# Gated recurrence: the scan's input product on GpSimd, small carry passes in three-operand form, the floor pass ahead of the table passes

## The diff under test

- `inputs(s)`, the product of the damped values `rv` and the gains `q` that becomes the scan's input, is issued by GpSimd instead of VectorE, with the same shapes (128x512, float32). GpSimd's loop does nothing else.
- VectorE waits for that product before it overwrites `rv` (one buffer, next unit) and `q` (two buffers, two units later).
- `carry_new` and `carry` use scalar_tensor_tensor with a factor of 1.0 instead of tensor_tensor.
- `exponents(s)` goes before the chunk work of a group's first step, followed there by `floors(s)`; the six table passes then go before the state scan. In the other steps `floors` stays where it was.

```diff
@@ gpsimd
+                def inputs(s):
+                    G = s // NG
+                    pool.wait_ge(s_rv, s + 1)
+                    pool.wait_ge(s_ez, s + 1)
+                    if G >= 2:
+
+                        pool.wait_ge(s_mix, (2 * G - 3) * NG + s % NG + 1)
+                        pool.wait_ge(s_new, (G - 1) * CPB)
+                    nc.gpsimd.tensor_tensor(st[:, G % 2, :, s % NG, 1:SLOTS], chunks(rv[:]), chunks(q[:, s % 2]),
+                                            ALU.mult).then_inc(s_wt, 1)
+
+                for s in range(US):
+                    inputs(s)
@@ vector, clamp
+                    if s >= 2:
+                        dve.wait_ge(s_wt, s - 1)
                     nc.vector.scalar_tensor_tensor(out=q[:, par], in0=e[:, par, 0], scalar=2.0, in1=e[:, par, 0],
@@ vector, damped_values
+                    if s:
+                        dve.wait_ge(s_wt, s)
                     nc.vector.scalar_tensor_tensor(out=chunks(rv[:]), in0=cum[:, s % 2, :, 1:SLOTS], scalar=1.0,
...
-                def inputs(s):
-                    G = s // NG
-                    dve.wait_ge(s_rv, s + 1)
-                    dve.wait_ge(s_ez, s + 1)
-                    if G >= 2:
-
-                        dve.wait_ge(s_mix, (2 * G - 3) * NG + s % NG + 1)
-                    nc.vector.tensor_tensor(st[:, G % 2, :, s % NG, 1:SLOTS], chunks(rv[:]), chunks(q[:, s % 2]),
-                                            ALU.mult).then_inc(s_wt, 1)
@@ carry_new
-                    nc.vector.tensor_tensor(new[:], wn[:, c], st[:, G % 2, c, :, CHUNK], ALU.mult).then_inc(s_new, 1)
+                    nc.vector.scalar_tensor_tensor(out=new[:], in0=wn[:, c], scalar=1.0, in1=st[:, G % 2, c, :, CHUNK],
+                                                   op0=ALU.mult, op1=ALU.mult).then_inc(s_new, 1)
@@ carry
-                        nc.vector.tensor_tensor(st[:, G1 % 2, c1, :, 0], old[:], new[:], ALU.add).then_inc(s_inc, 1)
+                        nc.vector.scalar_tensor_tensor(out=st[:, G1 % 2, c1, :, 0], in0=old[:], scalar=1.0, in1=new[:],
+                                                       op0=ALU.mult, op1=ALU.add).then_inc(s_inc, 1)
@@ the loop of VectorE
-                    if 1 <= s <= US:
-                        inputs(s - 1)
                     if chunk and c:
                         carry(old_group, c)
+                    if s < US:
+                        exponents(s)
+                        if g == 0:
+                            floors(s)
                     if chunk and not c:
+                        chunk_tables(old_group)
                         recur(old_group, c)
-                        chunk_tables(old_group)
                         carry_old(old_group, c)
                         carry_new(old_group, c)
                         carry(old_group, c)
-                    if s < US:
-                        exponents(s)
...
-                    if s < US:
+                    if s < US and g:
                         floors(s)
```

## What the kernel has to compute

```python
a, i = sigmoid(a_proj + decay_bias), sigmoid(i_proj)
input_signal = sqrt(maximum(1.0 - a * a, 1e-08)) * (i * v)
...
cum_log = cumsum(log(maximum(dc, 1e-10)), axis=2)      # within chunks of 64 positions
cum_decay = exp(cum_log)
weighted = vc / maximum(cum_decay, 1e-10)
intra_state = cum_decay * cumsum(weighted, axis=2)
...
incoming_state = incoming_cum_decay * incoming_cum_weighted
states = intra_state + cum_decay * incoming_state
...
return h @ W_mix + b_mix
```

## The kernel as it stood

| | |
|---|---|
| time, median of 3 | 3255.5 us |
| the profiled execution, its own time | 3247.25 us |
| its span | 3245.5 us |
| PE busy | 3092.3 us (95%) |
| DVE busy | 1922.0 us (59%) |
| ACT busy | 1688.5 us (52%) |
| POOL busy | 705.0 us (22%) |

### Profiler output for the unedited kernel

The page is one execution under the profiler, slowest core; times in us unless marked ns, Lnnn a source line. Parts: engine busy times, 40 slices in busy tenths (PEclk is TensorE's granted clock), DMA queues, the critical chain, the costliest instruction groups (busy, mean ns, idle before and its releaser), DMA issues. The chain is left out here.

```text
span 3245.5 us, 46431 instructions
## 1 busy us (share of the span) xinstructions
PE 3092.3 (95%) x15196; PEld 1796.2 (55%) x15197; DVE 1922.0 (59%) x4751; ACT 1688.5 (52%) x3775; POOL 705.0 (22%) x847
## 2 busy tenths in 40 slices
PE   8899998998999999999998999999999999998999
PEld 4455555655666663333333666665555666666555
DVE  6999996452111136666664777776332777776342
ACT  5666662221222225666664888885221777776221
POOL 1000001652000024555533222221001111112111
PEclk9999999999999999999999999999999999999999
DMA  9900003103111120011101000000001000000000
GB/s 332 302 1 1 1 1 138 51 33 108 45 45 45 45 90 22 25 29 30 30 17 42 9 11 10 11 7 32 1 1 35 8 10 11 8 9 5 13 13 26
DMA packets 114253, 134.08 MB, mean 41 GB/s; under 512 B 14478, under 2 KB 100342, under 8 KB 113786
## 3 DMA queue, kind: packets, MB, share of 16 engines
q1 hardware_dynamic: 106042, 109.54, 10.4%
q0 software_dynamic: 7872, 21.77, 2.1%
q10 hardware_dynamic: 128, 0.10, 0.0%
HBM read 60.30 MB, written 60.83 MB: 37 GB/s over the span
## 5 line engine op out<-in xcount | busy, mean ns | idle before, releaser
L1801 DVE CUSTOM_DVE_ANT_0 sb_win_masked<-ps_win_pss,sb_win_around 128x384 f32<-128x384 f32 (+1 forms) x512 | 256.4, 538 | 178.2 <-PE ps_win_pss L1929 178.1
L2237 ACT ACTIVATE sb_loc_pr<-ps_loc_psw,sb_loc_nb,sb_loc_sc 128x256 f32<-128x256 f32 x512 | 281.2, 568 | 137.8 <-DVE sb_loc_nb L2382 137.8
L2464 PE MATMUL ps_loc_psa<-sb_stk_w,sb_loc_hT 128*128 128x512 f32 x768 | 348.1, 603 | 2.7 <-ACT sb_loc_hT L2204 2.7
L1929 PE MATMUL ps_win_pss<-sb_win_kT,sb_win_q 32*128 32x384 f32 (+1 forms) x1024 | 231.9, 524 | 36.1 <-DVE sb_win_qtok L1801 34.2
L1663 ACT ACTIVATE sb_win_pT<-ps_win_pst 128x512 f32<-128x512 f32 x368 | 199.8, 595 | 126.3 <-PE ps_win_pst L1940 124.6
L2464 PEld LDWEIGHTS ps_loc_psa<-sb_stk_w,sb_loc_hT 128*128 128x128 f32 x768 | 141.2, 190 | 177.6 <-issue 177.6
L2695 ACT ACTIVATE sb_mlp_gl<-ps_mlp_ps,sb_stk_col 128x512 f32<-128x512 f32 x96 | 65.9, 687 | 332.8 <-PE ps_mlp_ps L2787 332.8
L749 PE MATMUL ps_rec_psp<-sb_rec_hT,sb_rec_w 128*128 128x512 f32 x512 | 232.6, 598 | 0.8 <-DVE sb_keep_modf L504 0.8
L2741 DVE SCALAR_TENSOR_TENSOR sb_mlp_hid<-ps_mlp_ps,sb_stk_col,sb_mlp_gl 128x512 f32<-128x512 f32 (+1 forms) x112 | 75.1, 672 | 244.7 <-ACT sb_mlp_gl L2695 244.5
L1940 PE MATMUL ps_win_pst<-sb_win_qm,sb_win_kT 32*128 32x512 f32 x736 | 213.1, 652 | 1.5 <-ACT sb_win_pT L1663 0.8
L1352 DVE TENSOR_TENSOR sb_exp_hid<-ps_exp_ps,sb_exp_act_f 128x512 f32<-128x512 f32 x71 | 49.1, 692 | 278.6 <-PE ps_exp_ps L1386 278.6
(11 more groups left out here) (356 smaller groups left out, 6662.8 us busy)
## 6 DMA issues: line engine op xcount, KB each, us to landing
sorted_tokens<-sb_rec_blank SPq DMA_DIRECT2D x9, 4224.0 KB, 30.2
sb_exp_rows<-sorted_tokens SPq DMA_DIRECT2D x71, 128.0 KB, 2.0
expert_results<-sb_exp_res SPq DMA_DIRECT2D x71, 128.0 KB, 1.7
sb_moe_w_in<-in_L_ffn_w_in_eDF SPq DMA_DIRECT2D x8, 512.0 KB, 10.6
sb_moe_w_sw<-in_L_ffn_w_swiglu_eDF SPq DMA_DIRECT2D x8, 512.0 KB, 10.7
sb_exp_w_out<-in_L_ffn_w_out_eFD POOLq DMA_DIRECT2D x8, 512.0 KB, 8.8
sb_stk_angles<-in_angles SPq DMA_DIRECT2D x32, 128.0 KB, 3.8
sb_stk_xs_b<-sb_stk_y SPq DMA_DIRECT2D x64, 63.5 KB
```

The costliest lines, as they stand in the source:

```text
L1801: nc.vector.tensor_tensor_reduce(masked[:, pair % 2, j, 0:keys], pss[:, (n + j) % PLAIN, 0:keys], around[:, first:first + keys], 1.0, -3e3 ...
L1929: nc.tensor.matmul(pss[:, n % PLAIN, 0:len(keys) * P], q[rows, u % RINGS, g], kT[rows, keys[0]:keys[-1] + 1].rearrange("p a n -> p (a n)") ...
L2237: e = nc.scalar.activation(pr[:, hf, h], psw[:, hf, h // 2, h % 2 * 256:h % 2 * 256 + 256], ACT.Exp, scale=sc8[:, b, hh:hh + 1], bias=nb[: ...
L2464: t = nc.tensor.matmul(psa[:, c], hT[:, b, k, 1 - k:P + 1 - k], w[:, k, c * 512:(c + 1) * 512], start=(k == 0), stop=(k == KD - 1))
```

## On the chip

The edit cost 0.92% of the run time.

| | before | after |
|---|---|---|
| time, median | 3254.9 us (4 runs) | 3283.4 us (4 runs, 3282.5 to 3287.0) |
| span of the profiled execution | 3245.5 us | 3281.5 us |
| PE, DVE, ACT, POOL busy | 3092.3, 1922.0, 1688.5, 705.0 us | 3110.5, 1944.8, 1687.7, 788.8 us |

The ratio is 1.0092 (95% interval 1.0081 to 1.0104): the change made the kernel 28 us slower, where 15 us less had been forecast. The two profiled executions lie 36 us apart because that of before was one of the quicker ones (3247.25 us against a median of 3254.9), so the loss is read from the medians and from the recurrence itself.

The account below looks back on a forecast made before the run. VectorE and a nearly full TensorE were taken to bound the recurrence: of 41.6 us off VectorE, TensorE's idle time allowed about 20 us, and three quarters of that, 15 us, gave 3240.5 us, range 3232 to 3254 us.

Parts of the forecast that it names:

- Takes one pass of 693 ns per unit off VectorE, 41.6 us: Recurrence: moving the product frees VectorE of 693 ns per unit, some 41 us if VectorE alone were the limit.
- The way to the other side: Recurrence: GpSimd and VectorE hinder each other at memory; 0.9 us lost per unit gives about 3268 us; slower: chance 0.10.
- The price of 1274 ns on GpSimd: Recurrence's moved product: it takes 1274 ns on GpSimd, by a pass of the same size elsewhere.
- The new wait should rarely bite: Recurrence, after the damped values: VectorE has about 2.2 us of other passes before it needs the old gains free.
- About 20 us is the ceiling: Recurrence: time shrinks only until TensorE has no idle time left, so about 20 us at most can go.
- the discount to 15 us: Recurrence: two nearly full engines waiting in turns don't reach the ceiling, so three quarters of it, 15 us, was taken.
- The small passes in three-operand form and the new order remove nothing: Recurrence: the small passes' three-operand form and the new order of a group's first step remove nothing.

## Review

### Why the prediction was wrong

**The main cause.** The product on GpSimd reads SBUF for 1.27 us per unit, and in that time VectorE got through no pass with two inputs in SBUF; the passes that follow the product's start are such passes. The 128x8 carry pass, the last of the three that carry a chunk's end on, was held for about 1.02 us in 48 of its 62 executions and went from 168 to 961 ns in the mean, 49 us in all; the floor pass, the second of the two 128x512 passes on the gains, gained 10 us. That stands against 41.6 us of products saved. With GpSimd's product replaced by fills, which read nothing, the same kernel took 3233.4 us instead of 3283.4. With an unused product added to the kernel before, for which nothing waited, it took 3299.2 us; with an unused fill, 3254.3 us. The Trainium skill (SBUF — State Buffer, Who interferes with whom) says that a VectorE instruction with two SBUF inputs contends with a GpSimd instruction that reads SBUF, and not with one that only writes. The runs here agree: the product stretches a two-input pass to 1.19 us, the fill leaves it at 0.17 us.

**"Takes one pass of 693 ns per unit off VectorE, 41.6 us".** This step failed. The prediction took the product's time off VectorE and put nothing on the other side of the sum, as if the two engines ran beside each other. The runs showed some 59 us of stretched passes in its place. The relief was sized too high as well: in a step with a carry, the stretch of VectorE's work around the product took 1.41 us before and 0.96 us with fills in the product's place, so 0.45 us came back and not 0.69. With the hold of 1.02 us it takes 1.98 us, 0.57 us more than before. The recurrence ended 24.9 us later.

**The way to the other side.** It was named, passes stretched beside the product, with 3268 us at an assumed 0.9 us of loss per unit, and given a chance of 0.10. It is what happened, with a stretch of 1.02 us in the carry pass. Its price was low by 15 us: it assumed 0.9 us where 1.02 us were lost in a step with a carry, and a relief of 0.69 us where 0.45 came back. The chance was the larger mistake, and the trace of before could have raised it. The price of 1274 ns on GpSimd was taken from the local stack without a look at its neighbours; VectorE's and GpSimd's timelines there are:

```profile
1800.23 0.69 DVE L2336 TENSOR_TENSOR sb_loc_t<-ps_loc_psa,sb_loc_tc 128x512 f32<-128x512 f32 x1 [0.36 <-PE ps_loc_psa L2464]
1800.84 0.75 DVE L2340 TENSOR_TENSOR sb_loc_t<-ps_loc_psa,sb_loc_ts 128x256 f32<-128x256 f32 x2
1801.62 0.69 DVE L2345 TENSOR_TENSOR sb_loc_t<-sb_loc_t 128x512 f32<-128x512 f32 x1
```

```profile
1799.96 1.28 POOL L2150 TENSOR_TENSOR sb_loc_t<-sb_loc_t 128x512 f32<-128x512 f32 x1 [3.93 <-DVE sb_loc_t L2328]
```

There the two do overlap without harm, and each VectorE pass under the product reads PSUM; the first with both inputs in SBUF begins after the product's end at 1801.24. In the recurrence's unit steps the one pass that reads PSUM is that on the damped values, and the product can't start before it has ended, as it multiplies what this pass writes.

**"The new wait should rarely bite".** This is VectorE's wait for GpSimd's product before it overwrites one of its inputs. It held: no wait of VectorE for the product shows in the trace, and with fills behind the same waits the kernel gained 20 us.

**"About 20 us is the ceiling", set by TensorE.** For the relief by itself the number came out: 3253.8 - 3233.4 = 20 us with the fills in the product's place (3253.8 us is the median of the kernel before in the same series), TensorE busy for 59.4 of 60 us, and the discount to 15 us wasn't needed. In part that is luck. The recurrence alone ended 25.2 us earlier (its last addition begins at 506.7 us against 531.9), which is past the ceiling: the sum had counted TensorE's idle time alone, and its granted clock rose too, from 0.97 to 1.00. That only 20 us of it are in the medians is not explained by these runs.

**"The small passes in three-operand form and the new order remove nothing".** This held: with the product back on VectorE and both of them kept, the time was 3257.1 us, ratio 1.0007 (0.9992 to 1.0021). With the product on GpSimd and the small passes in two-operand form, the carry pass took the same 961 ns.

### What to carry to other kernels

Before work moves from VectorE to GpSimd, look at what VectorE runs in the time of the moved instruction: in these runs a pass with two SBUF inputs stood still until GpSimd's read had ended, so the moved work cost VectorE most of its GpSimd duration (1.02 of 1.27 us) where 0.45 us had been saved. It cost VectorE nothing under a pass that takes an input from PSUM, and a fill, which reads nothing from SBUF, cost nothing under passes with two SBUF inputs. And look at what stands between dependent small passes: work that is taken out from there gives back less than its duration. A tiny pass whose mean duration jumps, like 128x8 elements in 961 ns, is the sign of such a hold; the wait views didn't show it, since the time is booked as busy.

### What the runs showed of the hardware

- The size and the form of the held instruction made no difference. Passes with two SBUF inputs, of 128x8 and of 128x512 elements, in two-operand and three-operand form, ended only when GpSimd had, or behind it. Once a pass with a single SBUF input was held as well, a scaling of 128x64 elements that otherwise takes 0.20 us: here are VectorE's timeline of the kernel after and GpSimd's.

```profile
525.40 1.23 DVE L607 TENSOR_SCALAR sb_rec_c<-sb_rec_tc 128x64 f32<-128x64 f32 x1
```

```profile
525.32 1.26 POOL L391 TENSOR_TENSOR sb_rec_st<-sb_rec_rv,sb_rec_q 128x512 f32<-128x512 f32 x1 [3.30 <-DVE sb_rec_rv L586]
```

- For this scaling a fill wasn't free either. In the kernel with the fills in the product's place, one began at 475.25 us and took 0.53 us, and the scaling beside it took 0.48 us:

```profile
475.36 0.48 DVE L608 TENSOR_SCALAR sb_rec_c<-sb_rec_tc 128x64 f32<-128x64 f32 x1
```

- The holding works both ways, by who comes first: the product took 1.27 us where it met no running two-input pass (50 times of 64) and 1.66 us where it did.
- A wait of TensorE cost more than itself. After a wait of 5.0 us in the kernel after, the granted clock was 0.50 from 298.0 to 302.5 us, the 1.2 GHz level, and four matmuls of 128x512 took 3.62 us where they otherwise took 1.88 us at 2.4 GHz. The kernel before has this too: after a wait of 2.5 us the granted clock was 0.61 in the mean from 284.5 to 288.0 us, and four such matmuls took 3.33 us. In the kernel with the fills in the product's place the longest wait of this kind was 1.9 us and the granted clock was 1.00 in every stretch from 140 to 440 us, against 0.97 before and 0.94 to 0.97 after. TensorE's timeline of the kernel after, then of the kernel before:

```profile
287.63 1.88 PE L759 MATMUL ps_rec_psv<-sb_rec_hT,sb_rec_w 128*128 128x512 f32 x4
...
298.86 3.62 PE L759 MATMUL ps_rec_psv<-sb_rec_hT,sb_rec_w 128*128 128x512 f32 x4
```

```profile
284.47 0.66 PE L790 MATMUL ps_rec_pst<-sb_keep_ident,sb_rec_oT 128*128 128x128 f32 x4 [2.52 <-ACT sb_rec_oT L443]
284.96 3.33 PE L749 MATMUL ps_rec_psv<-sb_rec_hT,sb_rec_w 128*128 128x512 f32 x4
```
